# Decoder kernel: pair transposes one ahead, head scores on two PE row groups, shared expert in fp32

**Profiler page.** One profiled execution on the slowest core, in us unless ns is written; L12 is line 12 of the kernel. 1 busy time (PEld: TensorE's weight loads), 2 busy tenths in 40 slices (PEclk: granted clock), 3 DMA queues, 4 the chain that ended last, 5 costly groups with the idle time before them and its releaser, 6 DMA issues.

```text
span 686.0 us, 8270 instructions
## 1 busy us (share of the span) xinstructions
PE 471.7 (69%) x2404; PEld 361.7 (53%) x2404; DVE 415.3 (61%) x1329; ACT 227.9 (33%) x640; POOL 201.7 (29%) x290
## 2 busy tenths in 40 slices
PE   6979992500000079459999977889998886679970
PEld 6964462400000077347777776757677465568870
DVE  5049766999899994635322235577775145834454
ACT  2366920300000113212312102388884445135510
POOL 5013150020000043034463122454432311065344
PEclk8999997655555568569999998999999998679995
DMA  5301021294100097411121040060007001035623
GB/s 165 115 3 31 9 32 32 37 153 74 15 0 8 1 306 228 112 49 51 32 86 55 31 131 1 0 200 2 1 1 230 1 0 53 3 106 164 139 88 112
DMA packets 48776, 49.00 MB, mean 71 GB/s; under 512 B 14673, under 2 KB 41877, under 8 KB 48509
## 3 DMA queue, kind: packets, MB, share of 16 engines
q1 hardware_dynamic: 40972, 33.34, 17.0%
q0 software_dynamic: 7760, 15.14, 9.2%
HBM read 36.11 MB, written 9.31 MB: 66 GB/s over the span
## 4 chain that ended last, share of the span: by engine, by line
PE 45%; DVE 32%; issue 6%; DMA 4%; ACT 4%; POOL 4%; SPq 3%; POOLq 0%; DVEq 0%; ACTq 0%
PE ps L1121 37%; PE ps L1124 8%; DVE big L1704 7%; DVE mtmp L1699 3%; SPq L553 2%; POOL big L848 2%; DVE rk L2010 1%; DVE rk L2009 1%; DVE big L2017 1%; DVE big L1745 1%; DVE big L1746 1%; SPq L549 1%; ACT big L866 1%; DVE big L1760 1%; DVE big L1790 1%
## 5 line engine op out<-in xcount | busy, mean ns | idle before, releaser
L1121 PE MATMUL ps<-big,ctxT_r 128*128 x368 | 111.4, 435 | 0.0
L866 ACT ACTIVATE big<-ps 112x448 f32<-112x448 f32 (+4 forms) x82 | 49.4, 621 | 86.6 <-PE ps L1121 42.4
L1121 PEld LDWEIGHTS ps<-big,ctxT_r 128*128 128x128 f32 x368 | 65.9, 195 | 15.7 <-issue 10.6
L1121 PE MATMUL ps<-ones,esel 8*112 8x1 f32 x2 | 0.5, 330 | 103.8 <-DVE esel L1769 103.8
L1124 PE MATMUL ps<-ident,big 112*112 112x112 f32 (+5 forms) x401 | 61.4, 282 | 15.0 <-DVE big L2017 5.0
L1124 PEld LDWEIGHTS ps<-ident,big 112*112 112x112 f32 (+5 forms) x401 | 48.6, 152 | 41.2 <-DVE big L2017 16.2
L1121 PE MATMUL ps<-big 112*128 112x112 f32 (+4 forms) x370 | 68.7, 333 | 1.5 <-PE ps L1121 0.6
L1704 DVE TENSOR_TENSOR_SCAN big<-mtmp,big 32x47 f32<-32x47 f32 x248 | 62.6, 287 | 11.6 <-DMA big<-Vc_r 11.6
L866 ACT ACTIVATE ctxT_r<-ps 128x256 f32<-128x256 f32 (+3 forms) x74 | 31.1, 432 | 75.7 <-PE ps L1124 66.5
L1121 PEld LDWEIGHTS ps<-ones,esel 8*112 8x112 f32 x2 | 0.4, 279 | 104.2 <-DVE esel L1769 104.2
L1121 PEld LDWEIGHTS ps<-big 112*128 112x128 f32 (+2 forms) x370 | 46.0, 192 | 4.7 <-issue 2.4
(11 more groups left out here) (272 smaller groups left out, 1034.4 us busy)
## 6 DMA issues: line engine op xcount, KB each, us to landing
big<-in_L_ffn_W SPq DMA_DIRECT2D x16, 512.0 KB, 7.0
routed<-Vc_r SPq DMA_DIRECT2D x29, 128.0 KB
big<-in_ctx SPq DMA_DIRECT2D x4, 750.0 KB
ctxT_r<-in_ctx POOLq DMA_DIRECT2D x4, 750.0 KB, 18.4
big<-in_L_ffn_Wg SPq DMA_DIRECT2D x16, 128.0 KB, 2.6
big<-in_L_ffn_Wu SPq DMA_DIRECT2D x16, 128.0 KB, 2.6
big<-in_L_ffn_Wd SPq DMA_DIRECT2D x16, 128.0 KB, 2.6
normed<-N_r SPq DMA_DIRECT2D x2, 896.0 KB, 5.2
```

The costliest lines, as they stand in the source:

```text
L866: return nc.scalar.activation(dst, src, func, **kw).then_inc(free[act], 1)
L1121: return nc.tensor.matmul(dst, lhsT, rhs, start=first, stop=last)
```

**Old kernel.**

| what | value |
|---|---|
| median of 3 runs | 689.41 us (689.25 to 691.4) |
| the profiled execution: its own time | 688.05 us |
| its span in the trace | 686.0 us |
| mean granted clock of PE | 0.832 |
| PE busy | 471.7 us (69%) |
| DVE busy | 415.3 us (61%) |
| ACT busy | 227.9 us (33%) |
| POOL busy | 201.7 us (29%) |

**Task.**

```python
x = x + L0_attn(layernorm(x))            # one head, causal
x = x + L0_xattn(ctx, layernorm(x))      # dynamic time warping between ctx and x, rows of x gathered
x = x + L0_ffn(layernorm(x))             # 8 experts of 256-512-256, best two per token
x = x + L1_attn(layernorm(x))            # 16 heads of 16, rotary turn by position, softmax, wo
x = x + L1_xattn(layernorm(x), ctx)      # one head of 256, 375 context rows, softmax
x = x + L1_ffn(layernorm(x))             # shared expert of 256, and 16 experts of 128, best two per token
```

**Patch.**

- **Fillers and pair transposes of the QKV stage.** 60 fillers instead of 40. The first pair is transposed ahead of the loop, and each following pair ahead of the matmuls of the pair before it.
- **Scores by two row groups.** A step is now a pair of heads and a quarter of the sequences. For each even step `scores(n)` makes four matmuls, each with the 32 rows of two sequences and 224 columns, alternating between two neighbouring groups of 32 rows and two banks. POOL masks the keys of a pair of heads once for four steps, by the parity of the sequence (`parity`). `Vz` holds four heads instead of two, `Px` moves to the space of QKV, and 20 fillers stand ahead of the first transposes of probabilities.
- **Expert loads.** Four experts are loaded before the loop, and twelve after its last transposes.
- **Context attention.** `pair_turn` at n = 6 and 8 instead of 5 and 7, `pair_logits` at n = 7 and 9, after the values. ACT takes the copies in that order.
- **Shared expert in plain fp32.** The hi and lo parts, and ACT's and DVE's work for them, are gone; PE makes fp32 matmuls from `NT`, `WSf` and `hx`.

```diff
-        WARM = ((20, 0), (0, 0), (0, 0), (40, 0), (0, 0), (6, 2))
+        WARM = ((20, 0), (0, 0), (0, 0), (60, 0), (20, 0), (6, 2))
...
         for n in range(NG + LV):
-            if n < NG:
-                (r_s1[n],) = ring.take(act)
+            if n < NG and n % 2 == 0:
+                r_s1[n], r_s1[n + 1] = ring.take(scored, scored)
...
-            sp.wait_ge(full, r_s1[NG - 1].n + 1)
+            sp.wait_ge(full, r_pt1[NG - 1].n + 1)
...
+            for hp in range(NH // 2 + 1):
+                if hp < NH // 2:
+                    if hp >= 3:
+                        pool.wait_ge(full, r_s1[QP * (hp - 2) - 1].n + 1)
+                    nc.gpsimd.tensor_tensor(Km[:, hp % 3].rearrange("p (e j n) -> p e j n", e=2, j=2),
+                                            view(big, o_qt + (NH + 2 * hp) * T, [[T, 2], [0, 2], [1, T]]),
+                                            view(big, o_par + 4, [[0, 2], [1, 2], [0, T]]), ALU.mult)\
                         .then_inc(s["keys_masked"], 1)
...
             for b in range(B + 1):
...
-                if b in (5, 7):
-                    ln_scale(5, ((b - 5) // 2,))
                 if b >= 1:
...
+                if b in (6, 8):
+                    pair_turned(turn5[(b - 6) // 2], (b - 6) // 2)
                 if b in (5, 7):
-                    pair_turned(turn5[(b - 5) // 2], (b - 5) // 2, NTs1[0])
+                    ln_scale(5, ((b - 5) // 2,))
...
             keep_warm(turn3[0], WARM[3][0])
+            pair_turn(turn3[0], 3, 0)
 
             for i, slot in enumerate(r_qkv):
                 b = i // 2
                 if i % 4 == 0:
-                    pair_turn(turn3[b // 2], 3, b // 2)
+                    if b // 2 + 1 < B // 2:
+                        pair_turn(turn3[b // 2 + 1], 3, b // 2 + 1)
...
+            def scores(n):
+
+                hp, q = n // QP, n % QP
+                pe.wait_ge(s["keys_masked"], hp + 1)
+                dst = [bank(r_s1[n + a])[0:T, :] for a in range(2)]
+                for e in range(2):
+                    for a in range(2):
+                        rows = slice(32 * (q + a), 32 * (q + a) + 32)
+                        last = mm(dst[a][:, 2 * e * T:(2 * e + 2) * T], QKVT[rows, 0, (2 * hp + e) * T:(2 * hp + e + 1) * T],
+                                  Km[rows, hp % 3, 2 * e * T:(2 * e + 2) * T])
+                        if e:
+                            filled(last)
+
             for n in range(NG + LV):
-                if n < NG:
-                    h = n // 2
-                    pe.wait_ge(s["keys_masked"], n + 1)
-                    filled(mm(bank(r_s1[n])[0:T, 0:HT], QKVT[:, 0, h * T:(h + 1) * T], Km[:, n % 3]))
+                if n < NG and n % 2 == 0:
+                    scores(n)
                 if LT <= n < NG + LT:
                     m = n - LT
+                    if m == 0:
+                        keep_warm(r_pt1[0], WARM[4][0])
...
-                if n in (5, 7):
-                    pair_turn(turn5[(n - 5) // 2], 5, (n - 5) // 2)
                 if n in (6, 8):
-                    pair_logits(g1[0], turn5[(n - 6) // 2], wr1, E1, (n - 6) // 2)
+                    pair_turn(turn5[(n - 6) // 2], 5, (n - 6) // 2)
                 if n >= 2:
...
+                if n in (7, 9):
+                    pair_logits(g1[0], turn5[(n - 7) // 2], wr1, E1, (n - 7) // 2)
...
-                    filled(split_mm(bank(slot)[:, 0:HT],
-                                    lambda a, k: w[a][:, (2 * k + gu) * F1:(2 * k + gu + 1) * F1],
-                                    lambda a, k: NTs1[a][:, k, x_cols(h)], KD))
+                    dst = bank(slot)[:, 0:HT]
+                    for k in range(KD):
+                        last = mm(dst, WSf[:, e, (2 * k + gu) * F1:(2 * k + gu + 1) * F1], NT[:, k, x_cols(h)],
+                                  k == 0, k == KD - 1)
+                    filled(last)
...
-            pair_lo(0)
-            pair_lo(1)
             gates(2, g1[0], E1, *(picks_of(rt, E1, a)[:, 0:HB] for a in (1, 0, 2)), bs=slice(0, HB))
-            shared_lo(0)
-            pair_lo(2)
-            pair_lo(3)
             gates(3, g1[1], E1, *(picks_of(rt, E1, a)[:, HB:B] for a in (1, 0, 2)), bs=slice(HB, B))
```

More of the change, by code:

```diff
@@ L388, in decoder_kernel @@
         turn3, r_qkv = {}, []
+        (turn3[0],) = ring.take(parted)
         for q4 in range(B // 2):
-            (turn3[q4],) = ring.take(parted)
+            if q4 + 1 < B // 2:
+                (turn3[q4 + 1],) = ring.take(parted)
             r_qkv += ring.take(*[dve] * 4)
@@ L406, in decoder_kernel @@
             if n >= LV:
-                h, g = (n - LV) // 2, (n - LV) % 2
-                if h % 8 == 0:
-                    r_o1[h // 8, g] = ring.open(BANKS - 2 + g)
-                if h % 8 == 7:
-                    ring.close(r_o1[h // 8, g], act)
+                _, _, key, first, last = value_step(n - LV)
+                if first:
+                    r_o1[key] = ring.open(BANKS - 2 + key[1])
+                if last:
+                    ring.close(r_o1[key], act)
         ring.turns += [BANKS - 2, BANKS - 1]
@@ L1043, in _ @@
                 if n >= LV:
-                    h, g = (n - LV) // 2, (n - LV) % 2
-                    if h % 8 == 7:
-                        copy(r_o1[h // 8, g], NT[:, h // 8, x_cols(g)], bank(r_o1[h // 8, g])[:, 0:HT])
+                    _, _, key, _, last = value_step(n - LV)
+                    if last:
+                        copy(r_o1[key], NT[:, key[0], x_cols(key[1])], bank(r_o1[key])[:, 0:HT])
             def query(h, m):
@@ L1094, in shared_act @@
                     copy(r_up1[e][2 * h], sg[:, e, x_cols(h)], bank(r_up1[e][2 * h])[:, 0:HT], ACT.Silu)
-                for h in range(2):
-                    sc.wait_ge(free[dve], r_up1[e][2 * h + 1].count)
-                    nc.scalar.activation(hxs[0][:, e, x_cols(h)], sg[:, e, x_cols(h)], ACT.Copy)\
-                        .then_inc(s["hx_hi_ready"], 1)
             shared_act(0)
@@ L1437, in _ @@
                     m = n - LV
-                    h, g = m // 2, m % 2
-                    slot = r_o1[h // 8, g]
-                    pe.wait_ge(s["values_spread"], h + 1)
+                    hp, q, key, opens, closes = value_step(m)
+                    slot = r_o1[key]
+                    pe.wait_ge(s["values_spread"], 2 * hp + 2)
                     wait_act(r_pt1[m])
-                    dst = bank(slot) if h % 8 == 0 else ps[:, slot.bank, :]
-                    for j in range(HB):
-                        lo = 112 + (g * HB + j) * 128 - h % 8 * HD
-                        last = mm(dst[:, j * T:(j + 1) * T], Vz[:, h % 2, lo:lo + 128], PxT[:, m % 3, j * T:(j + 1) * T],
-                                  h % 8 == 0 and j == 0, h % 8 == 7 and j == HB - 1)
-                    if h % 8 == 7:
+                    dst = bank(slot) if opens else ps[:, slot.bank, :]
+                    for j in range(4):
+                        h, b = 2 * hp + j // 2, 2 * q + j % 2
+                        lo = 112 + b * 128 - h % 8 * HD
+                        col = b % HB * T
+                        last = mm(dst[:, col:col + T], Vz[:, h % NVZ, lo:lo + 128], PxT[:, m % 3, j * T:(j + 1) * T],
+                                  opens and j == 0, closes and j == 3)
+                    if closes:
                         filled(last)
@@ L1503, in shared_up @@
             def shared_up(e, halves=(0, 1)):
-                w = [WXs[:, e, a] for a in range(2)]
-                pe.wait_ge(s["shared_lo_ready"], e + 1)
+                pe.wait_ge(s["shared_loaded"], 48 * NS1)
                 for i, slot in enumerate(r_up1[e]):
```

131 lines of the change are left out of this document (55 added, 76 removed).

**Effect.** The kernel now needs 2.6% less time.

The changed kernel takes **674.16 us** (median of four runs) against 689.33 for the kernel before beside it: ratio 0.9742, interval 0.9706 to 0.9778. Forecast: 675.0. Measured again later it stood at 0.9738 (0.9700 to 0.9775). The profiled execution took 671.22, its span is 669.4: 16.6 shorter than before. One or two runs of five of the kernels (one of four for the changed kernel, two of four for the one with the old context order) fell into a state with a lower clock throughout; all ranges and ratios here leave them out, and the changed kernel's other three took 671.22 to 674.89, 673.43 in the median.

What follows compares the result with a forecast made beforehand. A chain changing hands from stage to stage was taken to bound the kernel, each edit priced in its stage: 2.0 + 5.8 + 6.3 = 14.1 off the profiled 688.05, so 673.9; 1.4 above for the median, 675. Range 669 to 684.

Steps and rivals of the forecast that it cites:

- QKV: Second attention's QKV: transposes one pair ahead and 60 fillers save 3.0 us if the clock holds, 1.3 if not; taken 2.0.
- Heads' loop: Heads' loop: two steps fall from 4.45 to 4.0 us by rarer POOL masks and partly overlapping scores; 5.8 us saved together.
- fillers' pass: Start of the heads' loop: two score pairs and 20 fillers put the first transposes 0.9 us later, but keep the clock up.
- Context and gates: Context attention to the gates: 6.9 us earlier second gates, less 0.6 charged for `shared_up(0)`, sum 6.3.
- Context values: Context attention: stalls of 2.28 us filled, last values complete at 569.6 against 574.66; 5.0 us, at worst 1.
- Gates: Second `gates`: start at 576.9 instead of 583.81, without `pair_lo` and `shared_lo`; 6.9 us earlier, the context loop's 5.0 included.
- `ranks` behind `shared_up(0)`: After the second gates: half of `shared_up(0)` on PE ahead of `ranks`, done at 582.8, wanted at 582.1; 0.6 us charged.
- Tail: Shared expert's end: PE ends 2 us later, hidden behind POOL's row gathers with 2.9 us to spare; 0.
- (a): Heads' loop: row groups run one after the other or emptied pipes eat the overlap, circle 4.3 to 4.5; 681; chance 0.20.
- (b): Context loop: the stall only moves, 2 us per pair coming back; 679; chance 0.11.
- (c): Heads' loop: PE loses its high clock, the kernel ends slower, some 720 if in all circles; chance 0.04.
- (d): Heads' loop: circle falls to ACT's floor, 3.7, and the QKV clock holds; 670; chance 0.05.

Runs made afterwards that it cites:

- the one with the old context order: The changed kernel with pair transposes and logits of the context loop put back one step earlier; two runs took 676.72 and 677.64 us.
- tiny-mask kernel: The kernel before with POOL's key masks cut to 1 of each head's 112 columns from step 3 on; 681.77 us, ratio 0.9877.
- the eight executions above: Profiled executions with the new transpose order, 60 fillers and nothing in the 1.82 us gap; second QKV stage 35.87 to 39.41 us, 37.5 in the mean.
- one-row-group kernel: The changed kernel with both score matmuls of a pair on the same 32 rows; 678.21 us, ratio 0.9809.
- the scores moved: The changed kernel with the next pair's scores between the transposes and values of each odd step; 668.0 us, ratio 0.9660.

**Why the prediction came out right, and where it was off.**

**QKV, 2.0 against 4.7 in the profiled execution and 3.4 in the mean (40.88 less 37.5).** The step that failed is the size of this term; its mechanism holds. I gave the order 3.0 with a kept clock and 1.3 without. Measured, the order is 2.5 at either clock, and a kept clock is 2.2 on top, so the ends were 4.7 and 2.5. With the clock kept I was 1.7 too low: the fourth transpose stands 27.22 after the fillers' start (forecast 426.0 - 397.5 = 28.5), since the first groups could start 16.61 and not 17.8 after it, and the last two pairs take 8.96, not 9.4. The 17.8 rests on the earlier trace rows, from an execution in which DVE waited 0.87 for a gather's landing ahead of the second pair's sums: they start 11.36 after the fillers there, 10.47 and without a wait in the changed kernel, 10.28 in the tiny-mask kernel, whose code is that of before up to here. Such waits come and go between executions, so I took an accident of one trace for the stage's pace. And 60 fillers do keep the clock, though only in three of the eight executions above, which the 2.50 us of idle in the earlier trace rows had made me doubt.

**Heads' loop, 5.8 against 6.0.** The circle is 4.08 where I took 4.0. From the last QKV group the fifth transposes (step 4) stand at 21.04, before at 22.28, so the start gained 1.2 where I had 0.4, and the rest 4.8 where I had 5.4: two misses that nearly cancel. The mechanism that pays is the one named first, POOL's masks, as the kernel with tiny masks shows. Inside the circle the model was wrong: I had only neighbouring records overlap (five units, 0.93) plus up to 0.1 for emptied pipes. The two steps' scores overlap fully (0.75), and 0.26 comes on top around them. The sum, 1.01, is close by luck. Of the two rules of the Trainium skill, "TensorE: Matmul & The Clock Gate", Part 3 (distinct row groups run together) holds, with 0.75 saved per pair. "TensorEngine Tiling (Array Packing)", Key Properties (a change of mode drains) fits the remaining 0.19 to 0.26 per pair; no run separates a drain from other causes. The shifts came as forecast (0.17, one in four held at 0.77). The fillers' pass was forecast to delay the first transposes by 0.9 in all; they stand 13.81 after the last QKV group, in the kernel before 13.84. What I underrated is the clock there: without those fillers 4.4 us are lost.

**Context and gates, 6.3 against 6.1.** Right in sum, by three terms of which two were off in opposite directions: luck in part. Context values: 5.0 forecast, 31.04 - 25.72 = 5.3 measured. Gates: 1.9 forecast (6.9 less 5.0), 0.6 measured (from the last values to the second gates 9.09 before, 8.52 now): I priced transposes, copy and logits at 2.8 us, and from the transposes (564.32) to the gates (568.23) they take 3.9. (The items of that sum, 0.45 + 3.9 + 1.4 + 1.4, make 7.15 and not the 7.3 written.) `ranks` behind `shared_up(0)`: 0.6 charged, nothing lost; from the second gates to the experts it is 19.59 now and 19.81 before. `shared_up(0)`'s half took the 6.0 foreseen at the low clock, and its end at 573.8 is just in time.

**Tail, 0 against 1.3 gained.** PE's downs end 2.3 us later after `shared_up(1)`'s start (13.1 against 10.8) and DVE's last addition 2.0 later (18.99 against 17.01), as foreseen; the waits for rows that stood between the sums (0.28 and 1.61) are gone in exchange, and the last sum ends 27.03 after that start against 27.11. So the 2 us were hidden, and with them the cover is used up. My "2.9 us to spare" and "which end the kernel whatever PE does" were false: after the additions there are 7.4 us of sums, so the room was 681.68 - 671.58 - 0.61 - 7.44 = 2.05, and beyond it a delay of 3.6 costs 8.7. The 1.3 lie behind the last sum, in the output's stores (3.1 us to the end of the span, 4.3 before); no run ties them to an edit.

**Rivals.** (a) fell with the 0.94 pair; its circle (4.3 to 4.5) was right, as the 4.46 of the one-row-group kernel shows. (b) fell with waits of 0 and 0.21. (c) didn't happen in the changed kernel; without the fillers PE had the low clock for the first circles, not for good, and once in part with them. (d) didn't happen in this kernel; with the scores moved its circle comes, set by PE and not by ACT.

**What to carry to other kernels.**

Before crediting a new order of matmuls, look at who else holds the waiting engine: here shorter masks on POOL, alone, gave the loop stage all that the changed kernel gains there (6.2, against 6.0), and the overlap only keeps the row groups from costing it again. When a piece of a chain is removed, price it again after the other edits: the 3.1 us of DVE work became 0.6 at the next gates. A busy share near 1 doesn't name the bound where records overlap; the pace from start to start does. Where a stage is called hidden, test the cover with a known delay: 3.6 us of fillers cost 8.7 where the profile seemed to promise room.

**What the runs showed of the hardware.**

Scores of 32 rows issued in turn on different row groups overlap fully, four groups as well: 16 records of 224 columns in 0.97 us; issued as eight on one group and then eight on another they took 2.55. A pair of 32-row scores among full-height matmuls costs 0.19 beyond its work when alone and 0.26 inside the circle, probably for the change between the two. After the same 1.82 us of idle the granted clock was 1.00 in three executions and 0.74 to 0.77 in three others of equal code up to there; after 4.28 us it was 0.50. And DVE's additions beside POOL's row gathers were held by 2.8 to 3.2 us at times, five of them until the gathers were over; why is open.
